# End of the second block: the second normalisation's scaling on ScalarE, and the wait for gamma at its first use

## The edit

VectorE no longer writes the twice normalised rows. It computes one column per tile, minus the mean times the reciprocal root, and ScalarE writes the rows as scale times y plus that column. The waits for the row buffer (its store and its turn) move to ScalarE with it, placed behind the two square roots and ahead of the copies. VectorE's wait for gamma moves from ahead of the first sum to ahead of the first product with gamma, which in the program's order comes after the second tile's sum.

```diff
--- before.py
+++ after.py
@@ -2164,6 +2164,7 @@
     mv = room.take("cs_mv", [P, NT, 2, 2], F32)
     sd = room.take("cs_sd", [P, NT, 2], F32)
     rstd = room.take("cs_rstd", [P, NT, 2], F32)
+    offset = room.take("cs_offset", [P, NT], F32)
     k.fetched = Room(nc, k.AT_at).take("fetched", [P, NT, QW], F32R)
     slots_in = nc.alloc_semaphore("cs_slots_in")
     rows_in = nc.alloc_semaphore("cs_rows_in")
@@ -2172,6 +2173,7 @@
     whole = nc.alloc_semaphore("cs_whole")
     var_ready = [nc.alloc_semaphore(f"cs_var_ready{n}") for n in range(2)]
     root_ready = [nc.alloc_semaphore(f"cs_root_ready{n}") for n in range(2)]
+    offset_ready = nc.alloc_semaphore("cs_offset_ready")
     x3_ready = nc.alloc_semaphore("cs_x3_ready")
     x3_out = [nc.alloc_semaphore(f"cs_x3_out{u}") for u in range(RING)]
     turned = nc.alloc_semaphore("cs_turned")
@@ -2218,8 +2220,6 @@
                 nc.vector.bn_aggr(mv[:, t, n, :], stats[:, t, n, :]).then_inc(var_ready[n], 1)
 
             def first(t):
-                if t == 0:
-                    dve.wait_ge(rows_in, 16)
                 u = t % RING
                 dve.wait_ge(tile_in[u], 48 * (t // RING + 1))
                 if t >= RING:
@@ -2231,20 +2231,18 @@
             def second(t):
                 u = t % RING
                 dve.wait_ge(root_ready[0], t + 1)
+                if t == 0:
+                    dve.wait_ge(rows_in, 16)
                 ch.link(nc.vector.reciprocal(rstd[:, t, 0:1], sd[:, t, 0:1]))
                 ch.link(nc.vector.scalar_tensor_tensor(y[u][:], y[u][:], mv[:, t, 0, 0:1], gr[:], ALU.subtract, ALU.mult))
                 ch.link(nc.vector.scalar_tensor_tensor(y[u][:], y[u][:], rstd[:, t, 0:1], x_rows[u][:], ALU.mult, ALU.add))
                 spread(t, 1)
 
             def third(t):
-                u = t % RING
                 dve.wait_ge(root_ready[1], t + 1)
                 ch.link(nc.vector.reciprocal(rstd[:, t, 1:2], sd[:, t, 1:2]))
-                if t >= RING:
-                    dve.wait_ge(x3_out[u], 16 * (t // RING))
-                    dve.wait_ge(turned, t - RING + 1)
-                nc.vector.tensor_scalar(x3_rows[u][:], y[u][:], mv[:, t, 1, 0:1], rstd[:, t, 1:2], ALU.subtract,
-                                        ALU.mult).then_inc(x3_ready, 1)
+                nc.vector.scalar_tensor_tensor(offset[:, t:t + 1], mv[:, t, 1, 0:1], -1.0, rstd[:, t, 1:2], ALU.mult,
+                                               ALU.mult).then_inc(offset_ready, 1)
 
             for n in range(NT + 2):
                 if n < NT:
@@ -2260,6 +2258,15 @@
                 act.wait_ge(var_ready[n], t + 1)
                 nc.scalar.activation(sd[:, t, n:n + 1], mv[:, t, n, 1:2], ACT.Sqrt, bias=k.eps[:]).then_inc(root_ready[n], 1)
 
+            def scale(t):
+                u = t % RING
+                act.wait_ge(offset_ready, t + 1)
+                if t >= RING:
+                    act.wait_ge(x3_out[u], 16 * (t // RING))
+                    act.wait_ge(turned, t - RING + 1)
+                nc.scalar.activation(x3_rows[u][:], y[u][:], ACT.Identity, bias=offset[:, t:t + 1],
+                                     scale=rstd[:, t, 1:2]).then_inc(x3_ready, 1)
+
             def copy_turned(t):
                 act.wait_ge(turned, t + 1)
                 if t >= SLOTS:
@@ -2275,6 +2282,8 @@
                     root(n, 0)
                 if 1 <= n <= NT:
                     root(n - 1, 1)
+                if 2 <= n < NT + 2:
+                    scale(n - 2)
                 if 3 <= n < NT + 3:
                     copy_turned(n - 3)
                 if n >= 4:
```

## What the kernel has to compute

```python
x = _layernorm(x + _L0_gnn_ref(x, adj, ...), axis=-1)
x = _layernorm(x + _L1_gnn_ref(x, adj, adj), axis=-1)
x = _layernorm(x + _L2_gnn_ref(x, adj, ...), axis=-1)
x = _layernorm(x + _L3_gnn_ref(x, adj, weight, bias), axis=-1)

# the end of L2: Z is the sum of the hops and the attended rows
Y = X + Z
mu = Y.mean(axis=-1, keepdims=True)
var = Y.var(axis=-1, keepdims=True)
return (Y - mu) * jax.lax.rsqrt(var + LN_EPS) * gamma + beta

# the start of L3
support = jnp.matmul(x, weight)
output = jnp.matmul(adj, support)
return output + bias
```

## Where the time went without the edit

| what | value |
|---|---|
| time, median of 3 runs | 2616.47 us (2609.77 to 2619.61) |
| the profiled execution's own time | 2610.17 us |
| its span | 2608.4 us |
| busy over the span | PE 88%, DVE 64%, ACT 46%, POOL 11% |
| stretch 2387 to 2397 us (10 us) | PE 0.00, DVE 8.52, ACT 1.18 us busy, granted clock 0.50, DMA share 1.05 |
| stretch 2397 to 2407 us (10 us) | PE 4.92, DVE 9.51, ACT 1.65 us busy, granted clock 0.50, DMA share 0.86 |
| stretch 2407 to 2417 us (10 us) | PE 10.00, DVE 9.44, ACT 3.35 us busy, granted clock 0.93, DMA share 0.86 |
| stretch 2417 to 2427 us (10 us) | PE 8.70, DVE 9.51, ACT 3.71 us busy, granted clock 1.00, DMA share 0.83 |
| stretch 2464 to 2476 us (12 us) | PE 11.33, DVE 0.00, ACT 3.32 us busy, granted clock 1.00, DMA share 0.21 |

### One profiled run, no edit

The page is one execution under the profiler, slowest core; times in us unless marked ns, Lnnn a source line. Parts: engine busy times, 40 slices in busy tenths (PEclk is TensorE's granted clock), DMA queues, the critical chain, the costliest instruction groups (busy, mean ns, idle before and its releaser), DMA issues. The chain is left out here.

```text
span 2608.4 us, 30798 instructions
## 1 busy us (share of the span) xinstructions
PE 2283.6 (88%) x11984; PEld 1574.8 (60%) x11984; DVE 1668.1 (64%) x2363; ACT 1194.8 (46%) x1605; POOL 289.0 (11%) x201
## 2 busy tenths in 40 slices
PE   8779899999669997997999989896888888885898
PEld 4568799999437785553555445573555544553386
DVE  5840499998475234336665312499999999873745
ACT  4530599997232041112322211384888888611300
POOL 0000033333017200000000000041211000000000
PEclk9889999999889998998999989898889988997999
DMA  8140122220126265220000022262225122215564
GB/s 307 68 200 1 63 79 87 87 87 30 49 83 216 100 225 171 96 85 28 20 17 20 17 96 69 80 198 71 88 73 206 60 63 77 80 58 169 187 182 145
DMA packets 168026, 263.14 MB, mean 101 GB/s; under 512 B 13744, under 2 KB 83376, under 8 KB 163760
## 3 DMA queue, kind: packets, MB, share of 16 engines
q1 hardware_dynamic: 149440, 227.54, 26.1%
q10 hardware_dynamic: 18432, 33.56, 3.8%
HBM read 179.01 MB, written 82.05 MB: 100 GB/s over the span
## 5 line engine op out<-in xcount | busy, mean ns | idle before, releaser
L617 PE MATMUL hd_ps<-hd_V,hd_B 128*128 128x198 bf16 x4096 | 356.4, 250 | 13.3 <-DVE hd_B L561 7.6
L617 PEld LDWEIGHTS hd_ps<-hd_V,hd_B 128*128 128x128 fp8e4 x4096 | 354.2, 98 | 15.6 <-DMA hd_V<-values 6.0
L648 ACT ACTIVATE hd_B<-s1b,steep_s 128x2048 fp8e4<-128x2048 f32 x174 | 330.9, 1988 | 13.4 <-PE hd_ps L617 13.4
L1778 PE MATMUL n_banks<-X,n_WT 128*128 128x512 f32 x512 | 249.9, 639 | 34.4 <-ACT n_WT L1875 34.4
L1759 PE MATMUL n_banks<-X,n_columns 128*128 128x512 f32 x1024 | 244.7, 396 | 0.0
L576 DVE TENSOR_SCALAR hd_B<-s1b,minus_s 128x2048 fp8e4<-128x2048 f32 x82 | 149.1, 1882 | 137.2 <-PEq L2351 137.2
L1445 PE MATMUL n_banks<-X,n_WT 128*128 128x512 f32 x512 | 229.7, 596 | 7.0 <-ACT n_WT L1484 7.0
L1759 PEld LDWEIGHTS n_banks<-X,n_columns 128*128 128x128 f32 x1024 | 193.0, 188 | 47.1
L486 PE MATMUL lo_ps<-lo_V,AT 128*128 128x264 bf16 x1536 | 182.0, 281 | 25.6 <-ACT C L478 13.3
L1778 PEld LDWEIGHTS n_banks<-X,n_WT 128*128 128x128 f32 x512 | 101.4, 206 | 151.0 <-issue 131.8
L486 PEld LDWEIGHTS lo_ps<-lo_V,AT 128*128 128x128 fp8e4 x1536 | 149.1, 97 | 58.4 <-ACT C L478 13.6
(11 more groups left out here) (267 smaller groups left out, 3643.5 us busy)
## 6 DMA issues: line engine op xcount, KB each, us to landing
n_columns<-wide SPq DMA_DIRECT2D x32, 1024.0 KB, 6.0
raw<-in_adjT SPq DMA_DIRECT2D x16, 1024.0 KB, 5.8
s1b<-s_rows SPq DMA_DIRECT2D x16, 1024.0 KB, 6.5
ns_raw<-in_adj SPq DMA_DIRECT2D x64, 256.0 KB, 3.1
wide<-l_slots ACTq DMA_DIRECT2D x64, 256.0 KB, 2.5
values<-lo_V SPq DMA_DIRECT2D x16, 792.0 KB, 11.6
hd_V<-values SPq DMA_DIRECT2D x16, 792.0 KB, 4.4
fetched<-wide ACTq DMA_DIRECT2D x48, 256.0 KB, 2.8
```

The lines of the kernel that those rows point to most:

```text
L617: return nc.tensor.matmul(ps[q][:, i % QT // 2, (i % 2) * PARTS * BOTH:(i % 2 + 1) * PARTS * BOTH], B[h % 2][:, j, i * P:(i + 1) * P], V[h ...
L648: last = nc.scalar.activation(B[h % 2][:, j, :], s1b[h % 2][:], ACT.Sigmoid, bias=gat.steep_s2[:, j, h:h + 1], scale=STEEP, saturate=False)
L1778: last = nc.tensor.matmul(psO[xa_out(t) % 2], WT[c % 2][:, b, :], k.X[:, j, :], start=j == 0, stop=j == NT - 1)
```

## Expected

The prediction took VectorE to bound the stage once TensorE has its full clock: 13 x 0.36 = 4.7 us, less 0.46 for the hand-over, is 4.2 us less. It forecast 2612.2 us, from 2605 to 2618.

## Timing with the edit

New time over old: 0.9974, so close to no change.

The kernel after the change takes 2606.01 us in the median of 7 runs (2604.99 to 2608.63), the kernel before 2613.66 us in 7 runs beside them (2609.77 to 2619.61). The ratio is 0.9974 with a 95% interval of 0.9964 to 0.9985, so 6.8 us less (3.9 to 9.4), 0.26%: within 0.5%, and clear of noise. The two medians lie 7.65 us apart; the ratio with its interval is what the text goes by, here and for the experiments. The profiled execution after took 2604.99 us with a span of 2603.2 us, 5.2 us under the span before.

A forecast was written before the change was run, and what follows sets the result against it.

The forecast's parts named there:

- one stage of the program: The end of the second block, about 90 us long, the only place where the change was said to act.
- The main cause: VectorE bounds the stage once TensorE has its full clock; its shorter turn saves 0.36 us of 4.74 per tile.
- The count of tiles: TensorE is bound by its own queue from tile 13's turn on; thirteen earlier scalings shortened, 13 x 0.36 = 4.7 us.
- The hand-over, paid once: From VectorE's last operation on a tile to TensorE's turn: 0.60 us becomes 1.06, so 0.46 more, once.
- The rival that lost: Longer hand-over paid in every tile at TensorE's halved clock: 7.4 us lost against 5.8 gained, some 2618 us; no separate chance.
- ScalarE's price: ScalarE's scaling of the rows takes 0.81 us, as the same form does in an earlier stage, without a further table load.
- the size of one term: VectorE's one-column operation per tile, taken as 0.10 us in place of 0.46, so 0.36 us less.
- the forecast's zero: Stage's start: moving the gamma wait lets only the first sum start earlier, so it counts 0 us.
- fixed arrival: Stage's start: the second sum still waits 0.50 us for its own rows, at 2388.80, bound by their arrival.

## Review

### Why the forecast of a small gain held, and what it missed

The forecast was 4.2 us less, all of it from one stage of the program. The stage became 4.50 us shorter in the profiled executions, and the kernel 6.8 us faster by its timed ratio (3.9 to 9.4).

The forecast of the time itself is the weaker part. It was 2612.2 us, from 2605 to 2618, and 2606.01 lies only 1.0 us inside. Some 2.8 us of the difference are the starting point: the three runs that it counted from had a median of 2616.47 us, and seven have 2613.66. The rest is a timed gain above 4.2 us. That this range held was in part luck; the lengths inside the stage are what bear the mechanism out.

**The main cause.** VectorE set the pace of the stage, and the change took 0.38 us per tile from it. It worked almost without a pause (9.51 of 10 us busy) while TensorE waited 0.65 us in every tile. The 512-column scaling held VectorE's queue for 0.46 us, from its start to the next operation's, and the one-column offset that replaced it for 0.08. The period, from one tile to the next, fell from 4.74 to 4.36 us. The run that left ScalarE's new part in place and gave VectorE its old scaling back, into a buffer that nobody read, brought the period to 4.81 us and the time to 1.0011 of the kernel before (1.0002 to 1.0020). The scaling moved alone, with gamma's wait where it had been, gave 0.9981 (0.9972 to 0.9990), and left the same 83.75 us from the second tile's sum to the next stage as the whole change (83.77; 88.10 before).

**The count of tiles.** The forecast took 13 shortened tiles and not 16, because TensorE is bound by its own queue from the fourteenth turn on. That is what happened. From the first scaling to the fourteenth VectorE needed 61.64 us before and 56.74 after, 4.90 less; from the fourteenth turn to the next stage 16.84 us (2460.06 to 2476.90) became 16.94 (2456.38 to 2473.32).

**The hand-over, paid once.** The hand-over runs from the start of VectorE's last operation on a tile to the start of TensorE's turn of it. It was 0.60 us; now it is made of an offset, a crossing (some 0.05 us from one engine to the next), ScalarE's 0.81 us and another crossing. The forecast was 1.06 us, and the trace has 1.06 at the fourteenth tile (2455.32 to 2456.38). It shifts the whole pipeline once, by 0.46. The sum is then -4.90 + 0.46 = -4.44, with 0.17 from an earlier arrival of rows at the entry -4.61, and the 0.10 behind the fourteenth turn make it -4.51, beside the measured -4.50.

**The rival that lost, and when it would have won.** The feared case was a hand-over paid in every tile because ScalarE works in order and its copies wait for TensorE. In the change the scaling stands ahead of those copies, and it didn't happen, with TensorE's clock halved or not: the first fifteen scalings all began 0.19 to 0.20 us after the start of their offset. One of them at the halved clock, in the kernel after:

```profile
2402.94 0.16 DVE L2244 SCALAR_TENSOR_TENSOR cs_offset<-cs_mv,cs_rstd 128x1 f32<-128x1 f32 x1
...
2403.13 0.81 ACT L2267 ACTIVATE cs_x<-cs_y,cs_offset,cs_rstd 128x512 f32<-128x512 f32 x1
```

Only the sixteenth stood behind a copy of an older tile, until 2461.07 from its offset at 2458.63, and TensorE didn't come to it before 2464.26. With the scaling behind both copies of its step the feared case came: TensorE idled 1.39 us in each tile, the period rose to 5.48 us, and the time to 1.0060 of the kernel before (1.0044 to 1.0075), although ScalarE was busy 4.50 of 10 us. The forecast gave two reasons for a hand-over paid once: that ScalarE was busy only 3.7 of 10 us, and that no loop ran through it. Only the second carries it. What decided was not ScalarE's load but what stood ahead of the scaling in its queue.

**ScalarE's price.** The scaling ran at 0.81 us, with no further table load. The forecast took both from an earlier stage of the same kernel, where a square root starts at 771.17 us and the first scaling at 772.63 with no load between them. The Trainium skill, in "ScalarE: Activation LUTs", section "Table sets: the hidden batching unit", says that cheap functions such as identity are filler in every set; the trace agrees for the one set in use, with a single load of 1.28 us at the stage's start and square roots and scalings in turn behind it. The same page of the Trainium skill, section "What ACT_TABLE_LOAD costs", gives 186 ns + 0.833 ns per column and 93 ns for each pointer operand; with two of them and 512 columns that is an estimate of 799 ns, and the trace agrees with 813.

**What was missed: the size of one term.** The forecast took 0.10 us for the offset, from two one-column operations that start 0.08 apart, and so 0.36 per tile; it was 0.08 and 0.38. Over 13 tiles that is 0.2 us of the 0.3 between 4.2 and 4.5.

**The entry: the forecast's zero held, its fixed arrival didn't.** The forecast gave 0 for moving gamma's wait, since the second sum waited for its own rows in any case. With the wait in its old place it waited 0.50 and 0.62 us for them. With the wait moved, gamma's landing is in the traces too: counted from it, the second sum could have started 1.64 us later, and in each of those four profiles its rows came 0.4 to 0.6 us after that. So the move gained nothing in any of the six profiles, and the run with that move alone timed at 0.9997 (0.9988 to 1.0006), which agrees. What wasn't foreseen is that the arrival itself moves: the second sum stood 8.45 to 10.22 us behind the first load, so that stages can only be compared from the second sum on.

**What stays open.** The timed gain of 6.8 us is 2.3 more than the stage's 4.50. The interval (3.9 to 9.4) holds the stage's figure, so nothing need be explained. One source of such differences is seen in the next stage, which no edit touched. Its 512 products, in two stretches, took 121.54 us in the profile before and 119.99 in the profile after, with a granted clock of 0.95 and then of 1.00 in the second stretch. But they took 121.53 and 121.56 us with the scaling moved alone and with it behind the copies, and 124.11 and 124.34 us with gamma's wait moved alone and with VectorE's old scaling kept. What sets the clock there wasn't found. With one profile of each kernel it can't be put down to the change.

### What to carry to other kernels

When work moves from the engine that sets a stage's pace to one with room, count the queue time that it frees (start to next start, here 0.46, not the 0.55 us of its duration), less that of what takes its place (0.08), times the tiles up to the point where another engine takes over, and subtract the longer hand-over once. Once holds only as long as nothing ahead of the moved work in the new engine's queue waits for what the consumer does just before it needs that work: the same instruction two places further back turned 6.8 us of gain into 15.7 us of loss. Judge a small change in a long kernel by the length of its stage from a point behind the arriving data, since between executions the arrivals moved by 1.8 us and the next stage's products by 4.4, beside a change worth 4.5.

### What the runs showed of the hardware

- The granted clock of TensorE in one stretch of 128 products, untouched by any of the edits, differed from execution to execution between 0.91 and 1.00, and the stretch between 32.90 and 30.11 us. That is 2.8 us, more than half of the change's effect.
- The arrival of the second tile's rows, with the same transfers in the same order, varied between 8.45 and 10.22 us after the first load's issue. Gamma, issued between the first tile's rows and the second's, varied with them: it landed 6.3 to 8.1 us after the first load, and the second tile's rows 2.1 to 2.3 us behind it in every profile.
- A one-column operation of VectorE that lasts 0.16 us took only 0.08 us of its queue, since the next operation started over it; a 512-column one of 0.55 us took 0.46.
